# Cosine attention inside an eight-stage kernel: denominators on 32 rows, spread by transfers, two value banks, output bias by GpSimd

## Chip, cores and metric

One core of one Trainium2 chip runs the whole program: TensorE (PE), VectorE (DVE), ScalarE (ACT), GpSimd (POOL), and SyncE (SP), whose queue issues the transfers. All data is float32. The metric is the device time of one execution in microseconds.

## What is computed

The input is 16 sequences of 256 tokens of width 128. Eight stages run one after the other, each adding its output to `x`, which stays on the chip. The change touches the third alone, an attention with 16 heads of width 64, whose queries and keys are normalised to unit length:

```
x = x + attn(layernorm(x))

q, k, v = heads(x @ w_q), heads(k of x @ w_kv), heads(v of x @ w_kv)
q = q / norm(q) * exp(scale)
k = k / norm(k)
attn = softmax(q @ k.T, axis=-1)
out  = (attn @ v) merged over heads
return out @ w_out + b_out
```

The softmax is computed as `exp(s)` first; the sum over the keys (the denominator) divides the result of `exp(s) @ v` afterwards.

## The kernel before

`cosine_attention` works on 64 units `n`: 8 groups (`GROUPS`) of two sequences (4 tiles of 128 tokens, `GT`), times 8 pairs of heads (`PAIRS`). One loop over steps `i` from -8 to 71 is written out by hand for each engine, and every engine works through its own list in order, waiting on semaphores; no scheduler moves anything. In step `i` several units are under way:

- TensorE: first projection of unit `i` (`project`, L772), the sums of squares of unit `i-1` (`norm`, L785, four blocks of 32 rows side by side, in bank `X_BANK`), the scores of unit `i-2` for its first sequence (L798), the value projection (L778), the scores for the second sequence (L798), the second projection of unit `i` (L772), then for unit `i-3` and each of the two sequences the values (L812) and the denominators (L816: `ones` with 64 columns times the summed probabilities, so that each denominator stands on the 64 rows of its head, in `DEN_BANK`). In one step of eight there follows a transposition of the next group's normalised input (`turn_x`), in four of eight the output projection of one tile of the finished group (`project_out`, L826) with its bias as one more matmul (L827). Both use `X_BANK`, whose users `take_x` puts in a row. All three projections share `A_BANK`.
- VectorE: in one step of eight it measures the next group's input (`measure`, L933), in the next one it normalises it (`normalize_x`, L947). In each step: copy of the first projection (`take`, L954), `clamp` of the sums of squares (L960), `normalize` of unit `i-4` (L973: values times reciprocal denominators), copy of the second projection (L954), `unite` (L967, two operations: queries and keys times their inverse norms, both inputs in SBUF), `add_out` (L977).
- ScalarE: logarithm and exponential that make inverse norms (L873, L879), the exponentials of the first sequence (L896), a copy of the projected values (`copy_v`, L886), squares (L869), the exponentials of the second sequence, squares, and at the end the reciprocal denominators of unit `i-3` on 128x512 (`invert_den`, L903 and L905).
- SyncE: the four transfers (L738) that spread the inverse norms of unit `i-1` from 32 rows each to 128; `unite` waits for them.
- GpSimd: adds the two key tiles of the probabilities (L1006) for each sequence of unit `i-2`, as soon as its exponentials are done.

The values of unit `n` may be written when `normalize` has read those of unit `n-1`, since there is one `O_BANK`. `project_out` of a group waits until the last of its units is normalised.

## Time and profile before

| what | us |
|---|---|
| median of three runs | 6543.52 (6542.13 to 6544.08) |
| the profiled execution | 6534.91 |
| its span, from which the trace counts | 6533.1 |
| first projection of the cosine stage to its last output addition | 1020.6 to 1707.2 |
| mean granted TensorE clock over the span | 0.948 of 2.4 GHz |

Shares of the whole span: TensorE busy 91%, VectorE 66%, ScalarE 53%, GpSimd 35%. These are means over eight stages with different limits, so the section of rows below looks at the cosine stage alone, at one group of eight steps and one step of it. In the timeline a line gives start and length in us, engine, line of the kernel, operation and operands; a matmul's records can run into the next one's, so the length of a block on TensorE is read from start to start. What stands in brackets is the idle time ahead of it and what ended that.

### The profile page before, as it was taken

The numbers are of one execution on the slowest core, as the hardware profiler recorded it, in microseconds if no ns is written. First come the engines' busy times: TensorE is split into PE (matmuls) and PEld (weight loads), VectorE is DVE, ScalarE is ACT, GpSimd is POOL, SyncE is SP. The second block draws the span as 40 slices with busy tenths as digits, with TensorE's granted clock in tenths as the row PEclk, the third lists the DMA queues.
The fourth block names the chain that finished last, engine by engine and source line by source line (L and its number), as shares of the span: only waits on it lengthen the run. The fifth ranks groups of instructions, "written<-read, shape, count | busy, mean of one in ns | idle before, by whom it ended". The sixth has DMA issues, their size and how long they took to land.

```text
span 6533.1 us, 129746 instructions
## 1 busy us (share of the span) xinstructions
PE 5913.1 (91%) x51745; PEld 3255.2 (50%) x51745; DVE 4335.4 (66%) x7178; ACT 3443.6 (53%) x5560; POOL 2269.2 (35%) x1589
## 2 busy tenths in 40 slices
PE   7999888999777678998689999999999999999998
PEld 3555554445432224765445555555555555555554
DVE  4656433444278884333778888888878888888885
ACT  3444325666344443434556666666665666666664
POOL 0111101222034442000055555555555555555553
PEclk9999978999778888998899999999999999999998
DMA  5555301222100000000011111111111111111111
GB/s 138 115 116 118 88 0 39 51 50 52 43 5 0 0 0 1 1 0 1 24 33 31 39 43 36 34 47 36 32 43 40 34 40 40 34 37 45 38 36 26
DMA packets 278322, 259.09 MB, mean 40 GB/s; under 512 B 36469, under 2 KB 268950, under 8 KB 277526
## 3 DMA queue, kind: packets, MB, share of 16 engines
q1 hardware_dynamic: 277750, 251.14, 16.6%
q8 instruction: 398, 6.52, 0.4%
q14 instruction: 174, 1.43, 0.1%
HBM read 30.82 MB, written 2.10 MB: 5 GB/s over the span
## 4 chain that ended last, share of the span: by engine, by line
PE 38%; DVE 4%; issue 3%; POOL 3%; ACT 2%; DMA 0%; POOLq 0%; SPq 0%; DVEq 0%; ACTq 0%
PE banks L2222 8%; PE banks L2257 6%; PE banks L2292 5%; PE banks L2277 5%; PE banks L2235 4%; PE banks L2309 3%; PE banks L2331 2%; PE banks L2281 2%; DVE local_probs L2527 2%; PE banks L2242 2%; POOL local_rot L2621 1%; ACT local_probs L2423 1%; POOL local_ssum L2613 1%; DVE local_gate L2552 1%; PE banks L2305 1%
## 5 line engine op out<-in xcount | busy, mean ns | idle before, releaser
L2613 POOL TENSOR_TENSOR local_ssum<-local_sq 128x512 f32<-128x512 f32 x384 | 695.0, 1810 | 2140.9 <-ACT local_sq L2401 2140.7
L2621 POOL TENSOR_TENSOR local_rot<-local_rot,local_inv_all 128x512 f32<-128x512 f32 x768 | 958.8, 1281 | 90.5 <-DMA local_inv_all<-local_inv 90.1
L2222 PE MATMUL banks<-local_y,local_Wqkv 128*128 128x512 f32 x1536 | 821.1, 616 | 64.3 <-ACT local_sq L2401 61.5
L2423 ACT ACTIVATE local_probs<-local_probs,local_npeak 128x1152 f32<-128x1152 f32 x384 | 482.7, 1257 | 353.8 <-DVE local_probs L2527 353.8
L2527 DVE TENSOR_TENSOR local_probs<-banks,band 128x576 f32<-128x576 f32 x768 | 546.2, 753 | 183.4 <-PE banks L2257 178.1
L2507 DVE TENSOR_TENSOR local_rot<-banks,local_rotary_scaled 128x512 f32<-128x512 f32 x768 | 525.8, 685 | 190.0 <-PE banks L2222 184.1
L2401 ACT ACTIVATE local_sq<-banks 128x512 f32<-128x512 f32 x768 | 459.6, 598 | 242.7 <-DVE local_sin L2508 236.0
L2417 ACT COPY local_v<-banks 128x512 f32<-128x512 f32 x384 | 225.3, 587 | 594.7 <-PE banks L2235 594.2
L2514 DVE TENSOR_TENSOR local_rot<-local_rot,local_sin 128x1024 f32<-128x1024 f32 x384 | 502.5, 1308 | 41.1 <-DVE local_sin L2508 1.4
L2257 PEld LDWEIGHTS banks<-local_rot 32*128 32x128 f32 x12288 | 415.4, 185 | 225.1 <-issue 206.2
L2508 DVE TENSOR_TENSOR local_sin<-banks,local_rotary_scaled 128x512 f32<-128x512 f32 x768 | 522.6, 681 | 0.0
L2277 PEld LDWEIGHTS banks<-local_probs,local_v 128*32 128x32 f32 x12288 | 344.8, 110 | 299.8 <-issue 290.3
L2257 PE MATMUL banks<-local_rot 32*128 32x160 f32 (+1 forms) x12288 | 488.6, 295 | 0.0
L1329 POOL TENSOR_TENSOR mamba_seen<-mamba_state,mamba_c_wide 128x1024 f32<-128x1024 f32 x128 | 301.0, 2351 | 474.4 <-DVE mamba_state L1410 474.4
L2277 PE MATMUL banks<-local_probs,local_v 128*32 128x160 f32 (+1 forms) x12288 | 457.5, 289 | 0.5 <-DVE local_oT L2535 0.5
L2222 PEld LDWEIGHTS banks<-local_y,local_Wqkv 128*128 128x128 f32 x1536 | 263.9, 189 | 372.2 <-ACT local_sq L2401 248.9
L1006 POOL TENSOR_TENSOR cosine_summed<-cosine_probs 128x512 f32<-128x512 f32 x128 | 163.0, 1274 | 743.1 <-ACT cosine_probs L896 742.9
L2235 PE MATMUL banks<-local_Wqkv,local_y 128*128 128x512 f32 x768 | 396.0, 597 | 0.0
L2292 PE MATMUL banks<-local_oT,local_Wo 128*128 128x512 f32 x768 | 354.9, 605 | 0.9 <-ACT local_gate L2445 0.9
L1226 PE MATMUL banks<-mamba_seen,ident 128*128 128x512 f32 x512 | 290.0, 694 | 64.4 <-DVE mamba_xs L1417 42.3
L2309 PE MATMUL banks<-local_mlp_z,local_W 128*128 128x512 f32 (+1 forms) x576 | 328.2, 652 | 11.9 <-DVE local_gate L2552 4.2
L487 POOL TENSOR_TENSOR favor_summed<-favor_probs 128x256 f32<-128x256 f32 x128 | 93.1, 727 | 688.0 <-DVE favor_probs L443 688.0
(401 smaller groups left out, 10636.1 us busy)
## 6 DMA issues: line engine op xcount, KB each, us to landing
local_inv_all<-local_inv SPq DMA_DIRECT2D x768, 128.0 KB, 2.7
favor_half_norm_all<-favor_half_norm SPq DMA_DIRECT2D x512, 128.0 KB, 3.0
cosine_inv_all<-cosine_inv SPq DMA_DIRECT2D x256, 128.0 KB, 2.6
favor_rden<-favor_inv SPq DMA_DIRECT2D x256, 64.0 KB, 2.1
local_Wqkv<-in_L_ffn_Wqkv_quads SPq DMA_DIRECT2D x36, 256.0 KB, 2.9
local_Wo<-in_L_ffn_Wo_quads SPq DMA_DIRECT2D x6, 512.0 KB, 4.1
experts_w_W<-in_L_ffn_W SPq DMA_DIRECT2D x1, 2048.0 KB
out<-x SPq DMA_DIRECT2D x8, 256.0 KB, 2.3
```

Source lines behind the costliest of these rows:

```text
L2222: pe.matmul(seqs(banks[:, QK_BANK, :]), Wqkv[:, at:at + P], y_group(g), start=True, stop=True).then_inc(qk_projected, 1)
L2235: pe.matmul(banks[:, V_BANK, :], y[:, 2 * g + tile // ST, at:at + P], Wqkv[:, V_COLUMNS(half)], start=True, stop=True).then_inc(v_projecte ...
L2257: last = pe.matmul(banks[:, S_BANK + r, lo:hi], k[rows_r, half, at:at + P], q[rows_r, half, at:at + hi - lo], start=(half == 0), stop=(hal ...
L2277: last = pe.matmul(banks[rows_r, O_BANK, part * SEQ + at:part * SEQ + to], v[:, G % 2, s * ST + tile, c:c + 32], probs[:, e % 3, r, lo:hi] ...
L2292: last = pe.matmul(banks[:, X_BANK, :], Wo[:, j, :], oT[:, (QUADS * G + j // 2) % (QUADS + 1), j % 2, :], start=(j == 0), stop=(j == 2 * Q ...
L2309: pe.matmul(banks[0:m, X_BANK, :], W1[:, column + lo:column + lo + m], z[:], start=True, stop=True).then_inc(signal, 1)
L2423: act.activation(a, a, ACT.Exp, bias=npeak[:, layer:layer + 1], scale=SCALE).then_inc(exped, 1)
L2507: dve.tensor_tensor(seqs(rot[:, k % ROTATED, half, :]), raw, twice(table[:, m, 0, half, :]), ALU.mult).then_inc(cosined, 1)
L2508: dve.tensor_tensor(seqs(sin[:, m, half, :]), raw, twice(table[:, m, 1, half, :]), ALU.mult).then_inc(sined, 1)
L2527: dve.tensor_tensor(probs[:, e % 3, r:r + 2, :], banks[:, S_BANK + r:S_BANK + r + 2, 0:SCORES], consts["band"].unsqueeze(1).broadcast_to([ ...
L2613: pool.tensor_tensor(ssum[:, n % 2, m, :], sq[:, 0, :], sq[:, 1, :], ALU.add).then_inc(square_summed, 1)
L2621: pool.tensor_tensor(a, a, twice(inv_all[:, n % 2, m, of_seq(s)]), ALU.mult).then_inc(united, 1)
```

## The change

- The denominators come one step later, in the middle of the step behind the value projection, as four blocks of 32 rows (head and sequence) side by side in `X_BANK`. `DEN_BANK` is gone; `O_BANK` becomes two banks that take turns.
- `invert_den` then works on 128x256, between the squares and the exponentials of the second sequence. Four transfers per unit (`send_den`) spread its rows to the 64 rows of each head; `normalize` waits for them and comes a step later.
- The output projection of a group starts a step later. Its bias matmul goes; instead GpSimd adds the bias to the group's four tiles of `x` in one operation per group (`add_bias`), and the bias is loaded on 128 rows.

```diff
-    S_BANK, O_BANK, DEN_BANK, A_BANK, X_BANK = 0, 4, 5, 6, 7
+    S_BANK, O_BANKS, A_BANK, X_BANK = 0, (4, 5), 6, 7
...
-        g, t = divmod(i - PAIRS - 3, PAIRS)
+        g, t = divmod(i - PAIRS - 4, PAIRS)
...
+                def send_den(n):
+                    sp.wait_ge(den_inverted, n + 1)
+                    if n >= 2:
+                        sp.wait_ge(normalized, n - 1)
+                    for q in range(GB):
+                        for r in range(2):
+                            at = 32 * (2 * q + r)
+                            rows = inv_den[at:at + 32, n % 2, :]
+                            source = bass.AP(rows.tensor, rows.offset, [rows.ap[0], [0, 2], rows.ap[-1]])
+                            sp.dma_start(rden[r * HD:(r + 1) * HD, n % 2, of_seq(q)], source).then_inc(den_sent[n % 2], 16)
...
                     if (n := within(i - 1)) is not None:
                         send_inverse(n)
+                    if (n := within(i - 4)) is not None:
+                        send_den(n)
...
-                    pe.wait_ge(probs_summed, 2 * n + s + 1)
                     pe.wait_ge(v_copied, PAIRS * g + j // GT * GT + 2 * s + 2)
-                    if s == 0 and n:
-                        pe.wait_ge(normalized, n)
+                    if s == 0 and n >= 2:
+                        pe.wait_ge(normalized, n - 1)
...
-                    for r in range(2):
-                        rows_r = slice(r * HD, (r + 1) * HD)
-                        last = pe.matmul(banks[rows_r, DEN_BANK, of_seq(s)], consts["ones"][:, 0:HD], summed[:, n % 2, s, r, :],
-                                         start=True, stop=True)
-                    last.then_inc(valued, 1)
...
+                def denominators(n):
+                    pe.wait_ge(probs_summed, 2 * n + 2)
+                    take_x(den_logged, n + 1)
+                    for s in range(GB):
+                        for r in range(2):
+                            c = 2 * s + r
+                            last = pe.matmul(banks[32 * c:32 * c + 32, X_BANK, 0:SEQ], consts["ones"][:, 0:32], summed[:, n % 2, s, r, :],
+                                             start=True, stop=True)
+                    last.then_inc(den_summed, 1)
...
-                    pe.matmul(o, consts["ones"][0:1, 0:P], w["bo"][:], start=False, stop=True).then_inc(out_ready, 1)
...
+                    act.wait_ge(den_summed, n + 1)
+                    if n >= 2:
+                        act.wait_ge(den_sent[n % 2], 64 * (n // 2))
+                    a = inv_den[:, n % 2, :]
+                    act.activation(a, banks[:, X_BANK, 0:SEQ], ACT.Ln).then_inc(den_logged, 1)
                     act.wait_ge(den_logged, n + 1)
-                    act.activation(rden[:], rden[:], ACT.Exp, scale=-1.0).then_inc(rden_ready, 1)
+                    act.activation(a, a, ACT.Exp, scale=-1.0).then_inc(den_inverted, 1)
...
+                def add_bias(g):
+                    pool.wait_ge(normed, GT * (g + 1))
+                    pool.tensor_tensor(tiles(g), tiles(g), w["bo"][:].unsqueeze(1).broadcast_to([P, GT, D]), ALU.add).then_inc(biased, 1)
...
+                    if pair_of(n) == 1:
+                        add_bias(group_of(n))
```

On TensorE, a step with an output projection, from its first projection to its last matmul, before (a name on the left of the arrow is written, those on the right are read):

```order
L772 MATMUL banks<-cosine_xnT,cosine_w_Wqkv 128x512
L785 MATMUL banks<-cosine_sq,heads_of_pair 32x256 x4
L798 MATMUL banks<-cosine_qk 128x256 x4
L778 MATMUL banks<-cosine_w_Wqkv,cosine_xnT 128x512
L798 MATMUL banks<-cosine_qk 128x256 x4
L772 MATMUL banks<-cosine_xnT,cosine_w_Wqkv 128x512
L812 MATMUL banks<-cosine_probs,cosine_v 64x256 x4
L816 MATMUL banks<-cosine_summed,ones 64x256 x2
L812 MATMUL banks<-cosine_probs,cosine_v 64x256 x4
L816 MATMUL banks<-cosine_summed,ones 64x256 x2
L826 MATMUL banks<-cosine_w_Wo,cosine_oT 128x128 x8
L827 MATMUL banks<-cosine_w_bo,ones 128x128
```

The same step now, with the lines of the changed kernel:

```order
L786 MATMUL banks<-cosine_xnT,cosine_w_Wqkv 128x512
L799 MATMUL banks<-cosine_sq,heads_of_pair 32x256 x4
L812 MATMUL banks<-cosine_qk 128x256 x4
L792 MATMUL banks<-cosine_w_Wqkv,cosine_xnT 128x512
L836 MATMUL banks<-cosine_summed,ones 32x256 x4
L812 MATMUL banks<-cosine_qk 128x256 x4
L786 MATMUL banks<-cosine_xnT,cosine_w_Wqkv 128x512
L825 MATMUL banks<-cosine_probs,cosine_v 64x256 x8
L845 MATMUL banks<-cosine_w_Wo,cosine_oT 128x128 x8
```

The two pairs of 64-row matmuls behind the values (L816) and the bias (L827) are gone, and one row of four 32-row matmuls (L836) stands between the value projection and the second scores.

On ScalarE, one whole step before, from the logarithm of the norms:

```order
L873 ACTIVATE cosine_ss<-cosine_ss 128x256
L879 ACTIVATE cosine_inv<-cosine_ss,cosine_up 128x256
L896 ACTIVATE cosine_probs<-banks,cosine_npeak,cosine_peak 128x512 x2
L886 COPY cosine_v<-banks 128x512
L869 ACTIVATE cosine_sq<-cosine_qk 128x512
L896 ACTIVATE cosine_probs<-banks,cosine_npeak,cosine_peak 128x512 x2
L869 ACTIVATE cosine_sq<-cosine_qk 128x512
L903 ACTIVATE cosine_rden<-banks 128x512
L905 ACTIVATE cosine_rden<-cosine_rden 128x512
```

And now:

```order
L895 ACTIVATE cosine_ss<-cosine_ss 128x256
L901 ACTIVATE cosine_inv<-cosine_ss,cosine_up 128x256
L919 ACTIVATE cosine_probs<-banks,cosine_npeak,cosine_peak 128x512 x2
L908 COPY cosine_v<-banks 128x512
L891 ACTIVATE cosine_sq<-cosine_qk 128x512
L927 ACTIVATE cosine_inv_den<-banks 128x256
L929 ACTIVATE cosine_inv_den<-cosine_inv_den 128x256
L919 ACTIVATE cosine_probs<-banks,cosine_npeak,cosine_peak 128x512 x2
L891 ACTIVATE cosine_sq<-cosine_qk 128x512
```

The pair that makes the reciprocals has moved from the end, behind the second squares, to ahead of the second exponentials, and has half the columns.

In GpSimd's row, where there stood nothing but the sums, the bias of a group (L1036) now stands behind the first four sums and then behind every sixteenth: behind the second sum of a group's second pair.

## Rows read from the trace of the kernel before

**Rows 1.** Busy time by stretch: stretch, length, busy us of each engine, clock, DMA.
```profile
core 0 of [0], span 6533.1 us
...
1400.00:1500.00 100.00, 95.84 (x620) 51.06 (x619) 41.14 (x75) 62.84 (x109) 25.25 (x20) 1.00 0.23 53
```

**Rows 2.** Timeline, TensorE, one step: start, us, engine, line, operation, [idle before <-releaser].
```profile
1478.53 1.13 PE L772 MATMUL banks<-cosine_xnT,cosine_w_Wqkv 128*128 128x512 f32 x2
...
1479.58 0.64 PE L785 MATMUL banks<-cosine_sq,heads_of_pair 128*32 128x256 f32 x8
...
1480.15 1.14 PE L798 MATMUL banks<-cosine_qk 64*128 64x256 f32 x8
...
1481.22 1.13 PE L778 MATMUL banks<-cosine_w_Wqkv,cosine_xnT 128*128 128x512 f32 x2
...
1483.57 1.12 PE L772 MATMUL banks<-cosine_xnT,cosine_w_Wqkv 128*128 128x512 f32 x2 [0.16 <-ACT cosine_v L886]
...
1484.63 1.08 PE L812 MATMUL banks<-cosine_probs,cosine_v 128*64 128x256 f32 x8
...
1485.54 0.60 PE L816 MATMUL banks<-cosine_summed,ones 128*64 128x256 f32 x4
...
1485.97 1.03 PE L812 MATMUL banks<-cosine_probs,cosine_v 128*64 128x256 f32 x8
...
1487.37 2.05 PE L826 MATMUL banks<-cosine_w_Wo,cosine_oT 128*128 128x128 f32 x16
...
1489.35 0.48 PE L827 MATMUL banks<-cosine_w_bo,ones 1*128 1x128 f32 x2
```

**Rows 3.** Timeline, TensorE: first projections of steps 0, 1, 2, 3, 6, 0.
```profile
1426.48 1.12 PE L772 MATMUL banks<-cosine_xnT,cosine_w_Wqkv 128*128 128x512 f32 x2
...
1435.86 1.12 PE L772 MATMUL banks<-cosine_xnT,cosine_w_Wqkv 128*128 128x512 f32 x2
...
1446.29 1.12 PE L772 MATMUL banks<-cosine_xnT,cosine_w_Wqkv 128*128 128x512 f32 x2
...
1455.63 1.02 PE L772 MATMUL banks<-cosine_xnT,cosine_w_Wqkv 128*128 128x512 f32 x2
...
1489.76 1.13 PE L772 MATMUL banks<-cosine_xnT,cosine_w_Wqkv 128*128 128x512 f32 x2
...
1509.83 1.13 PE L772 MATMUL banks<-cosine_xnT,cosine_w_Wqkv 128*128 128x512 f32 x2
```

**Rows 4.** Timeline, the other engines in the step of rows 2.
```profile
1479.69 0.69 DVE L954 COPY cosine_qk<-banks 128x512 f32<-128x512 f32 x1 [0.77 <-PE banks L772]
...
1480.30 0.42 DVE L960 TENSOR_SCALAR cosine_ss<-banks 128x256 f32<-128x256 f32 x1
...
1481.61 1.43 ACT L896 ACTIVATE cosine_probs<-banks,cosine_npeak,cosine_peak 128x512 f32<-128x512 f32 x2
1481.73 2.48 SPq L738 DMA_DIRECT2D cosine_inv_all<-cosine_inv  x4
...
1485.46 1.27 POOL L1006 TENSOR_TENSOR cosine_summed<-cosine_probs 128x512 f32<-128x512 f32 x1 [1.07 <-ACT cosine_probs L896]
...
1486.28 1.60 DVE L967 TENSOR_TENSOR cosine_qk<-cosine_qk,cosine_inv_all 128x512 f32<-128x512 f32 x2 [0.86 <-DMA cosine_inv_all<-cosine_inv]
```

**Rows 5.** Timeline, VectorE, in step 1: normalising of the next group, then the clamp.
```profile
1437.60 1.11 DVE L947 TENSOR_SCALAR cosine_xn<-x,cosine_moments,cosine_rstd 128x128 f32<-128x128 f32 x4 [1.21 <-ACT cosine_rstd L856]
...
1439.23 0.41 DVE L960 TENSOR_SCALAR cosine_ss<-banks 128x256 f32<-128x256 f32 x1
```

**Rows 6.** Line L967, the unite: duration ns min/median/max; idle before it (us, times).
```profile
L967 DVE TENSOR_TENSOR cosine_qk<-cosine_qk,cosine_inv_all x128: 676/689/1104, 1038.2 to 1681.5; 128x512 f32<-128x512 f32 x128
...
  DMA cosine_inv_all<-cosine_inv: 73.4, 64
```

**Rows 7.** Line L2613, GpSimd's sum in the local stage: duration ns min/median/max.
```profile
L2613 POOL TENSOR_TENSOR local_ssum<-local_sq x384: 1262/1752/2270, 3275.2 to 6443.6; 128x512 f32<-128x512 f32 x192
```

**Rows 8.** Line L205, spread of the denominators in the favor stage: transfers to landing.
```profile
DMA to landing us min/median/max: 2.0/2.1/3.4
```

More of the change, by code:

```diff
@@ L811, in values @@
                             rows_r, c = slice(r * HD, (r + 1) * HD), (2 * j + r) * HD
-                            pe.matmul(banks[rows_r, O_BANK, of_seq(s)], v[:, g % 2, s * ST + tile, c:c + HD], probs[:, n % 2, s, r, tile, :],
-                                      start=(tile == 0), stop=(tile == ST - 1))
-                    for r in range(2):
-                        rows_r = slice(r * HD, (r + 1) * HD)
-                        last = pe.matmul(banks[rows_r, DEN_BANK, of_seq(s)], consts["ones"][:, 0:HD], summed[:, n % 2, s, r, :],
-                                         start=True, stop=True)
-                    last.then_inc(valued, 1)
+                            last = pe.matmul(banks[rows_r, O_BANKS[n % 2], of_seq(s)], v[:, g % 2, s * ST + tile, c:c + HD],
+                                             probs[:, n % 2, s, r, tile, :], start=(tile == 0), stop=(tile == ST - 1))
+                    if s == GB - 1:
+                        last.then_inc(valued, 1)
+                def denominators(n):
[7 more added lines that the diff above has]
+                    last.then_inc(den_summed, 1)
                 def project_out(tile):
@@ L823, in project_out @@
                     take_x(added, tile + 1)
-                    o = banks[:, X_BANK, 0:P]
                     for j in range(PAIRS):
-                        pe.matmul(o, oT[:, (PAIRS * g + j) % OUTS, t * P:(t + 1) * P], w["Wo"][:, j, :], start=(j == 0), stop=False)
-                    pe.matmul(o, consts["ones"][0:1, 0:P], w["bo"][:], start=False, stop=True).then_inc(out_ready, 1)
+                        last = pe.matmul(banks[:, X_BANK, 0:P], oT[:, (PAIRS * g + j) % OUTS, t * P:(t + 1) * P], w["Wo"][:, j, :],
+                                         start=(j == 0), stop=(j == PAIRS - 1))
+                    last.then_inc(out_ready, 1)
                 for i in range(FIRST, LAST + 1):
@@ L837, in _ @@
                         project_v(i)
+                    if (n := within(i - 4)) is not None:
+                        denominators(n)
                     if (n := within(i - 2)) is not None:
@@ L919, in _ @@
                         square(i, 0)
+                    if (n := within(i - 4)) is not None:
+                        invert_den(n)
                     if (n := within(i - 2)) is not None:
@@ L923, in _ @@
                         square(i, 1)
-                    if (n := within(i - 3)) is not None:
-                        invert_den(n)
                     if (g := group_at(i, 2 - PAIRS)) is not None:
@@ L969, in normalize @@
                 def normalize(n):
-                    dve.wait_ge(rden_ready, n + 1)
+                    dve.wait_ge(den_sent[n % 2], 64 * (n // 2 + 1))
                     if n >= OUTS:
                         dve.wait_ge(out_ready, GT * (group_of(n - OUTS) + 1))
-                    dve.tensor_tensor(oT[:, n % OUTS, :], banks[:, O_BANK, :], rden[:], ALU.mult).then_inc(normalized, 1)
+                    dve.tensor_tensor(oT[:, n % OUTS, :], banks[:, O_BANKS[n % 2], :], rden[:, n % 2, :], ALU.mult).then_inc(normalized, 1)
                 def add_out(tile):
                     dve.wait_ge(out_ready, tile + 1)
+                    dve.wait_ge(biased, tile // GT + 1)
                     dve.tensor_tensor(x[:, tile, :], x[:, tile, :], banks[:, X_BANK, 0:P], ALU.add).then_inc(added, 1)
@@ L990, in _ @@
                         clamp(n)
-                    if (n := within(i - 4)) is not None:
+                    if (n := within(i - 5)) is not None:
                         normalize(n)
@@ L1011, in _ @@
                         sum_probs(n, s)
-        restart(nc, [*first, *norms, *sems, *inv_sent])
+                    if pair_of(n) == 1:
+                        add_bias(group_of(n))
+        restart(nc, [*first, *norms, *sems, *inv_sent, *den_sent])
 def int4_linear(nc, x, banks, consts, w):
@@ L2747, in weights @@
         cosine.add("Wo", [P, PAIRS, D], t[f + "w_out"].rearrange("(j p) d -> p j d", p=P))
-        cosine.add("bo", [1, D], row(t[f + "b_out"]))
+        cosine.add("bo", [P, D], t[f + "b_out"].partition_broadcast(P))
         cosine.add("scale", [P, H], t[f + "scale"].rearrange("a h b c -> (a h b c)").partition_broadcast(P))
```

19 lines of the change are left out of this document (9 added, 10 removed).

## Prediction

> **What bounds the kernel now.** Only the cosine stage changes, some 690 us of the 6533.1 us span. I read first the table by stretches [rows 1]: in 100 us of the stage's middle TensorE (PE) is busy 95.84 us and its granted clock is 1.00, the upper level of 2.4 GHz. So PE's own chain is the first candidate, and the timeline of one step must say where it waits [rows 2]. From the start of the step's first projection (L772; I call this moment P): norms at +1.05, score of the first sequence +1.62, value projection (L778) +2.69, second projection +5.04, values +6.10, output projection (L826) +8.84, bias (L827) +10.82, next P +11.23. All of it is PE work except before the second projection: L778 to L772 takes 2.35, of which 1.05 is the value projection (a projection is 1.05, as at the step's start) and 1.07 the second score (as the first: L798 to L778), so 0.23 is a wait. The row puts 0.16 of it on ScalarE's (ACT's) L886. A step without an output tile is 11.23 - 2.39 = 8.84.
>
> I number the steps of a group 0 to 7 from the one in which VectorE (DVE) measures the next group. The starts of P [rows 3] give 9.38, 10.43, 9.34, then 34.13 for steps 3 to 5 and 20.07 for 6 and 7, 83.35 a group. Step 2 is 8.84 and 0.50 for four transposes. Steps 0 and 1 are longer because the measuring and normalising of the next group stand on DVE ahead of its copy (L954), and so delay everything that the clamp (L960) starts.
>
> That leads to the second chain, round DVE [rows 4]: copy at 1479.69, clamp 0.61 later, two activations on ACT, four transfers on SP, then the unite (L967), which ends at 1486.28 + 1.60 = 1487.88, 7.58 after the clamp. Only then does DVE come to the next step's copy. Round trip 0.61 + 7.58 = 8.19: under 8.84 today, so PE leads, but with 0.65 to spare.
>
> **What PE saves.** Two pairs of ones-matmuls go, 0.43 each from the L816 to the L812 behind it [rows 2]: -0.86. A block of four 32-row matmuls comes behind the value projection. The norm block (L785) has the same form and the same neighbours: 0.57 from its start to the score's [rows 2]. The nearest dearer block on PE is a projection, 1.05; I take 0.57 and keep both. That block sits where PE waited 0.23, so the wait goes. The bias matmul goes from 32 tiles, 0.41 each (1489.35 to 1489.76) [rows 2, 3]. So a step is 8.32 without an output tile (8.84 - 0.86 + 0.57 - 0.23) and 10.30 with one. If PE led everywhere this were 64 x 0.52 + 32 x 0.41 = 46 us, and more in steps 1 and 3, where ACT's end-of-step work stood in the way.
>
> **What moves on ACT, SP and DVE.** The reciprocal moves from the end of ACT's step to between square and second exponential, on 256 columns instead of 512. Such a pair already runs in this step, L873 and L879: from the clamp's end (1480.30 + 0.42) to the first L896 at 1481.61 is 0.89 with the hop [rows 4]. The new one lacks L879's extra operand, so between 0.70 and 0.86; I take 0.75. Ahead of the clamp ACT idles anyway, so this itself hides; but the second exponential ends 0.75 later, and GpSimd (POOL) starts its second sum 0.75 later: 1485.46 + 0.75 = 1486.21, against 1486.28 for the unite [rows 4]. **They now meet.** Today the sum ends at 1486.73 and the unite 1.15 after it. The unite's two operations are 0.676 us at best and up to 1.104 [rows 6], 1.60 together in [rows 4]: what is lost is the overlap with the sum. POOL loses likewise when it comes second: the local stage's sum of the same shape takes 1.752 in the median against 1.262 [rows 7]. So with the sum at 1486.21 to 1487.48 the unite ends at 1488.63, 8.33 after the clamp instead of 7.58. If the unite wins the start, the sum runs between its two halves and the end is the same within 0.1.
>
> The Trainium skill, "SBUF — State Buffer", section "Who interferes with whom", says that a VectorE instruction with two SBUF inputs and a GpSimd instruction that reads SBUF exclude each other, and that the one issued first keeps the shared port for the whole instruction. The 1.104 against 0.676 and the 1.752 against 1.262 agree; by that rule alone the sum below stands as it is, and without it the step would be PE's 8.32.
>
> The round trip is then 0.61 + 8.33 = 8.94, more than PE's 8.32. Steps without an output tile change hands, to DVE. By carry I mean how long after the next P the unite ends. The copy starts at the carry or at +1.16, the clamp 0.61 later (at +1.77 or later), the second projection 3.27 after the clamp (1480.30 to 1483.57) or at PE's own +5.38, the step ends 2.94 behind that.
> - Step 0 (behind a long step, no carry; clamp +2.31 from measuring, as today: 9.38 - 8.84 = 0.54 late): 5.58 + 2.94 = 8.52. Carry 2.31 + 8.33 - 8.52 = 2.12.
> - Step 1: normalising to clamp is 1.63 [rows 5], so clamp 3.75, step 9.96, carry 2.12.
> - Step 2: clamp 2.73, step 8.94 + 0.50 = 9.44, carry 1.62.
> - Step 3: clamp 2.23, step 8.44, carry 2.12. Step 4: clamp 2.73, 8.94 + 1.98 = 10.92, carry 0.14.
> - Steps 5 to 7: 10.30 each, led by PE.
>
> Together 78.18, against 83.35: **-5.17 a group**, -31.0 for groups 1 to 6. The last group, which measures nothing, goes from 4 x 8.84 + 4 x 11.23 = 80.3 to 8.32 + 8.60 + 2 x 8.94 + 10.92 + 3 x 10.30 = 76.6: -3.7. The first has no output tiles and runs its short steps at 8.94 instead of 8.84: +0.5 with the carry into the next. At the end four serial tiles lose their bias (-1.6) and the last reciprocal has to cross SP (+0.6): -1, between -2 and +3.
>
> Additions with cover. SP's four new transfers take 2.48 to issue by the existing burst's row [rows 4]; from the reciprocal's end near +6.3 to +8.8, and the next burst is due at 3.20 behind the next P, so nothing queues behind them. They land 2.1 us after issue in the favor stage, 3.4 at most [rows 8]: with the last issued near +8.2, at about +10.3, which is when the next step's normalising is due (+2.1 in it); a late one delays only that, and oT is wanted at +8.3. The two value banks and the wait of L973 cost nothing. GpSimd's bias (8 operations of the sum's 1.27) follows its sum in step 3; where it slips between the two halves of the unite, step 4 is 1.09 longer: 0 to 8.7 in all. I take 4.3, since the sum today catches one half of the unite and not both. Late landings: the unite waits 73.4 us for 64 transfers [rows 6], 1.15 each where the regular step shows 0.86 [rows 4], 18 us of lateness that today's slack takes up. Now half the steps have none, but there the sum already blocks 0.75: I charge 2, between 0 and 9. **Sum** -31.0 - 3.7 + 0.5 - 1 + 4.3 + 2 = -29. The profiled execution took 6534.9 (span 6533.1), 8.6 under the median of 6543.5; I carry the difference over: **6514**, 6510 to 6519 by the bias alone.
>
> **Rivals.**
> *PE leads everywhere.* If the unite gets the port twice ahead of the sum, it ends 5.98 + 2 x 0.676 = 7.33 after the clamp; the round trip, 7.94, is under 8.32. Steps 0 to 3 are 8.52, 8.96, 8.82, 8.32, a group 75.8, the gain 45.2 + 5.8 + 2.5 + 1 less 4 for late landings: 50, so 6493. For it: the two start within 0.1 us, and my 0.75 is an estimate. Against: in [rows 4] the overlap was always paid by the one that came later, and the second half of the unite comes later than the waiting sum.
> *The denominators cost PE more than they free.* At 1.05 instead of 0.57, long steps are 10.78; short ones hide it behind DVE. 32 x 0.48 = 15 back: 6530, within 0.2%. Against it stands the norm block's row.
> *Slower: the inverse's transfers queue behind the new ones.* If each step's four inverses land one whole burst (2.48) later, the unite ends at 5.98 + 2.48 + 1.35 = 9.8 after the clamp. Each us over 8.33 costs some four short steps in each of eight groups, 33 us: +48, less the 29, gives 6562. It decides from a landing about 2 us later than today's. For it: one transfer ring serves both, and single landings are late already. Against: SP reaches the new burst after the old one, and has 2.7 us left before the next.
>
> **How the numbers follow.** Forecast, unite and sum in each other's way: 0.63. PE leads: 0.22. Costlier denominators or the like, within 0.2% (13 us, about what a measurement of this kernel can tell from no change): 0.09. Slower: 0.06. Faster is 0.85 with the first two. The range runs from under the second case, 6488, to the third, 6530.
>
> **What would show it.** Starts of P 8.4 to 9 us apart in steps 2 and 3 and 10.3 in steps 5 to 7; the second sum and the unite overlapping at their starts, the unite's pair nearer 2.3 than 1.6; scores waiting for the unite in steps 1 to 4; no wait for L886; the 32-row block 0.57 from start to next. Wrong if short steps are 8.32 (second case), or the unite waits for its transfers beyond 6 us after the clamp.

## Result: 0.9965 of the time, and what the profile shows after

The changed kernel takes **6520.84 us** (median of 5, 6515.65 to 6522.74) against 6544.08 (5 runs, 6542.13 to 6545.66; the 6543.52 that the forecast started from is the median of the first three): ratio **0.9965** (95% interval 0.9952 to 0.9977), a small gain, but clear of 1. The forecast was 6514, range 6488 to 6530.

The execution profiled after has a span of 6520.8 us. From the cosine stage's first projection to the first instruction of the next stage (`int_rowmax` on VectorE) the time fell from 702.0 us (1020.6 to 1722.65) to 671.4 (1022.0 to 1693.36). The last and longest stage, `local`, whose code is the same in both, rose: from the first projection of its first group of four units to its last, 3174.7 us before, 3189.6 after. (The expectations below take the local stage over a longer stretch, 3302 and 3319 us.) So the two profiled executions differ by 12.3 us, where the stage alone had fallen by 30.6: from the local stage's first projection to the end of the program 17.2 came back, and the cosine stage began 1.3 later. The medians differ by 23.2; the execution profiled before lay 9 us under its median, the one after 2 above it.

The table by stretches, after, where [rows 1] stand for before (PE busy, PEld, DVE, ACT, POOL, clock):

```profile
1400.00:1500.00 100.00, 95.21 (x642) 46.61 (x640) 50.97 (x91) 60.55 (x118) 27.05 (x21) 1.00 0.34 80
```

TensorE is as busy as before, but more steps fit into the stretch. One step with an output tile in the timeline of TensorE, after, where [rows 2] stand for before; the last row is the next P:

```profile
1475.20 1.02 PE L786 MATMUL banks<-cosine_xnT,cosine_w_Wqkv 128*128 128x512 f32 x2
1476.16 0.64 PE L799 MATMUL banks<-cosine_sq,heads_of_pair 128*32 128x256 f32 x8
1476.73 1.14 PE L812 MATMUL banks<-cosine_qk 64*128 64x256 f32 x8
1477.79 1.12 PE L792 MATMUL banks<-cosine_w_Wqkv,cosine_xnT 128*128 128x512 f32 x2
1478.85 0.64 PE L836 MATMUL banks<-cosine_summed,ones 128*32 128x256 f32 x8
1479.42 1.13 PE L812 MATMUL banks<-cosine_qk 64*128 64x256 f32 x8
1480.48 1.13 PE L786 MATMUL banks<-cosine_xnT,cosine_w_Wqkv 128*128 128x512 f32 x2
1481.54 1.95 PE L825 MATMUL banks<-cosine_probs,cosine_v 128*64 128x256 f32 x16
1483.41 2.05 PE L845 MATMUL banks<-cosine_w_Wo,cosine_oT 128*128 128x128 f32 x16
1485.30 1.02 PE L786 MATMUL banks<-cosine_xnT,cosine_w_Wqkv 128*128 128x512 f32 x2
```

The 32-row block is 0.57 from start to next (1478.85 to 1479.42) and the wait of 0.23 ahead of the second projection is gone (the second score now takes 1.06 to it). The step is 10.10 instead of 11.23.

Now the other chain. The timeline after of two short steps, 2 and 3 of a group: GpSimd's second sum and bias, VectorE's unite, and the next P, copy and score behind the second one:

```profile
1512.10 1.27 POOL L1031 TENSOR_TENSOR cosine_summed<-cosine_probs 128x512 f32<-128x512 f32 x1 [1.79 <-ACT cosine_probs L919]
...
1512.26 2.26 DVE L991 TENSOR_TENSOR cosine_qk<-cosine_qk,cosine_inv_all 128x512 f32<-128x512 f32 x2 [0.89 <-DMA cosine_inv_all<-cosine_inv]
...
1520.92 1.27 POOL L1031 TENSOR_TENSOR cosine_summed<-cosine_probs 128x512 f32<-128x512 f32 x1 [1.79 <-ACT cosine_probs L919]
...
1521.06 3.36 DVE L991 TENSOR_TENSOR cosine_qk<-cosine_qk,cosine_inv_all 128x512 f32<-128x512 f32 x2 [0.87 <-DMA cosine_inv_all<-cosine_inv]
...
1521.27 1.13 PE L786 MATMUL banks<-cosine_xnT,cosine_w_Wqkv 128*128 128x512 f32 x2
...
1522.14 1.72 POOL L1036 TENSOR_TENSOR x<-x,cosine_w_bo 128x512 f32<-128x512 f32 x1
...
1524.34 0.68 DVE L978 COPY cosine_qk<-banks 128x512 f32<-128x512 f32 x1
...
1524.47 1.13 PE L812 MATMUL banks<-cosine_qk 64*128 64x256 f32 x8 [1.50 <-DVE cosine_qk L991]
```

The sum starts 0.16 and 0.14 ahead of the unite, and the unite's pair takes 2.26 where [rows 4] had 1.60. In step 3 the bias takes the port between the unite's halves: the pair takes 3.36, VectorE comes to the next copy 3.07 behind P, and the scores wait 1.50. The line of the unite, after, where [rows 6] stand for before:

```profile
L991 DVE TENSOR_TENSOR cosine_qk<-cosine_qk,cosine_inv_all x128: 677/693/1791, 1039.6 to 1647.9; 128x512 f32<-128x512 f32 x128
...
  DMA cosine_inv_all<-cosine_inv: 66.6, 64
...
  PEld banks L812: 41.2, 35
  PE banks L812: 24.1, 30
```

The longest half grows from 1104 to 1791 ns, and scores wait for it (30 times, 24.1 us, where it was 2 times and 3.8 us before), as the forecast wanted. The stage's end, after, on the engines that matter there. I call the time behind the last P the drain: no new unit starts in it, and the engines wait for each other in turn.

```profile
1648.60 1.13 PE L812 MATMUL banks<-cosine_qk 64*128 64x256 f32 x8 [3.01 <-DVE cosine_qk L991]
...
1655.98 0.69 DVE L997 TENSOR_TENSOR cosine_oT<-banks,cosine_rden 128x512 f32<-128x512 f32 x1 [6.15 <-DMA cosine_rden<-cosine_inv_den]
...
1656.82 3.00 PE L825 MATMUL banks<-cosine_probs,cosine_v 128*64 128x256 f32 x16 [3.00 <-DVE cosine_oT L997]
...
1659.75 1.08 PE L836 MATMUL banks<-cosine_summed,ones 128*32 128x256 f32 x8
...
1665.76 0.69 DVE L997 TENSOR_TENSOR cosine_oT<-banks,cosine_rden 128x512 f32<-128x512 f32 x1 [6.33 <-DMA cosine_rden<-cosine_inv_den]
```

Unit 63's values (1656.82) wait for the normalised unit 61, whose spread denominators come only behind scores that wait for the last unite; the last denominators are summed at 1659.75 and the last unit is normalised at 1665.76, 36.1 us behind the last P. Before, it was 1694.89, 30.1 behind it.

Term by term, in us (starts of P; the end is `int_rowmax`):

| part | forecast | measured |
|---|---|---|
| first group | +0.5 | -0.6 |
| groups 1 to 6, with bias slips and late landings | -31.0 + 6.3 | -30.6 |
| last group | -3.7 | -4.0 |
| rest of the drain | -1 | +4.6 |
| cosine stage | -29 | -30.6 |
| local stage | 0 | +14.9 |

(The 6.3 holds the slips and landings of all eight groups. A group is counted with all of its eight steps; the last one's eighth is 8.84 before and 10.10 after, so of the drain, 57.84 before and 63.72 after, 49.0 and 53.6 are left for its row here.)

### The profile page after: what moved, and what is told of

Its sections match the earlier page's. It is cut to its first block, busy times and chain, and to the rows that moved or that the text cites. A ratio compares the mean times of both kernels' runs of the same rounds, so it can differ in the third digit from the quotient of the medians.

```text
span 6520.8 us, 129965 instructions
## 1 busy us (share of the span) xinstructions
PE 5878.9 (90%) x51681; PEld 3219.8 (49%) x51681; DVE 4384.8 (67%) x7178; ACT 3402.6 (52%) x5560; POOL 2289.2 (35%) x1597
## 4 chain that ended last, share of the span: by engine, by line
PE 33%; issue 5%; DVE 5%; POOL 5%; ACT 2%; DMA 0%; POOLq 0%; DVEq 0%; SPq 0%; ACTq 0%
PE banks L2254 7%; PE banks L2289 6%; PE banks L2324 5%; PE banks L2309 4%; PE banks L2267 3%; PE banks L2341 3%; DVE local_probs L2559 2%; POOL local_rot L2653 2%; POOL local_ssum L2645 2%; PE banks L2363 2%; PE banks L2313 2%; PE banks L2274 1%; ACT local_probs L2455 1%; DVE local_gate L2584 1%; DVE local_sin L2540 1%
## 5 line engine op out<-in xcount | busy, mean ns | idle before, releaser
L1258 PE MATMUL banks<-mamba_seen,ident 128*128 128x512 f32 x512 | 289.2, 693 | 64.8 <-DVE mamba_xs L1449 42.3
```

## The experiments

All against the kernel before, measured beside each; "stage" and "local" are the two stretches named above, in the profiled execution.

| kernel | median us | ratio (95%) | stage | local |
|---|---|---|---|---|
| before, its profiled execution | 6544.08 | | 702.0 | 3174.7 |
| changed kernel | 6520.84 | 0.9965 (0.9952 to 0.9977) | 671.4 | 3189.6 |
| before, once more | 6536.15 | 0.9997 (0.9988 to 1.0006) | 703.8 | 3177.3 |
| bias in step 5 | 6513.91 | 0.9964 (0.9951 to 0.9977) | 665.4 | 3187.3 |
| second sum behind the unite | 6497.25 | 0.9941 (0.9928 to 0.9955) | 652.4 | 3187.5 |
| bias as a matmul again | 6519.82 | 0.997 (0.9959 to 0.9981) | 683.5 | 3180.3 |
| changed, 32 small matmuls | 6511.02 | 0.9957 (0.9943 to 0.997) | 670.7 | 3181.1 |
| before, 32 small matmuls | 6546.12 | 1.0008 (0.9999 to 1.0017) | 704.5 | 3187.3 |
| sum behind unite and normalising | 6491.47 | 0.9928 (0.9913 to 0.9943) | 648.8 | 3184.3 |
| that, with matmuls and drain order | 6480.94 | 0.9909 (0.9896 to 0.9923) | 645.1 | 3179.6 |
| reciprocals behind the exponentials | 6504.03 | 0.9944 (0.9931 to 0.9958) | 661.1 | 3187.4 |
| that, bias behind a first sum, matmuls | 6495.75 | 0.9928 (0.9914 to 0.9941) | 655.0 | 3180.8 |

**The kernel before, once more.** No edit.

> The kernel before, profiled once more, to see what of the difference between the two profiles is the change's. In the pair at hand the cosine stage (its first projection to the first instruction of the int4 stage) went from 702.0 to 671.4 us, while the local stage, whose code is the same in both, went from 3302 to 3319 us. Theory A, the local stage has a pace of its own in each execution: the cosine stage comes out at 702.0 within 0.5 again, the local stage away from 3302 by more than 3 us. Theory B, the change lengthens the local stage: it comes out at 3302 within 1 again.

The whole shows no difference. The two stretches came out 1.8 and 2.6 us longer than in the first profile, so neither theory was met to the letter (A wanted the stage within 0.5, B the local stage within 1). They give the scatter of such a reading, 2 to 3 us, and the 14.9 above lies far outside it.

**The bias two steps later.**

```diff
-                    if pair_of(n) == 1:
+                    if pair_of(n) == 3:
                         add_bias(group_of(n))
```

> The changed kernel, with GpSimd's bias placed behind the sums of a group's fourth pair instead of its second, so in step 5, a long step, instead of step 3. Theory 'the shared port goes by turns' (the bias slips between the two halves of the unite): step 4 falls from 11.77 to 10.70, all other steps stay, the unite in step 3 ends 8.30 after the clamp instead of 9.36; seven or eight groups, so the cosine stage falls from 671.4 to about 663. Rival 'TensorE's long step is simply dearer behind step 3' (output projection of the group's first tile waits for something else): step 4 stays at 11.77.

Step 4 fell from 11.77 to 10.71 and step 6 rose from 10.10 to 10.44, since the bias now splits the unite of step 5, which ends 9.38 after its clamp and so makes the step behind it longer. So one slip costs step 4 1.06, and it had happened in every group, not in half of them. The stage is 665.4, 2.4 more than expected, which is what step 6 lost.

**The second sum behind the unite.**

```diff
+                    if s == GB - 1 and n + 1 < N:
+                        pool.wait_ge(unit, 2 * n + 4)
                     pool.tensor_tensor(summed[:, n % 2, s], ...
```

> The changed kernel, with one wait more on GpSimd: the second sum of a unit waits for the unite of the next unit, so that the two no longer meet. Theory 'DVE's round trip with the port lost to the sum leads the short steps': the unite ends 7.35 after the clamp instead of 8.30, round trip 7.96, below TensorE's 8.22; steps 0 to 3 fall from 8.47, 9.84, 9.33, 8.32 to 8.47, 8.9, 8.7, 8.2, step 4 from 11.77 to 10.1, the first group's from 8.82 to 8.22; the cosine stage falls from 671.4 to about 645. Rival 'TensorE leads the short steps, the meeting is beside the path': the steps stay within 0.1, stage 671 or more. Rival 'the landing of the inverse norms is what is late': the unite still ends past 8 after the clamp.

The unite takes 1.29 and ends 7.2 to 7.4 after the clamp where no landing is late; steps 2 and 3 are 8.81 and 8.21, led by TensorE: the first rival's case, made to happen. The stage loses 19 us more (26 expected). Not all of it is the sum: GpSimd's bias stands behind this sum, so it now comes behind the unite as well, and step 4 falls from 11.77 to 10.20; the experiment before puts the slip alone at 1.06 a group, some 8 of the 19. Step 1 did not fall as expected (9.84 before, 9.83 now), and its timeline says why:

```profile
1482.19 1.29 DVE L991 TENSOR_TENSOR cosine_qk<-cosine_qk,cosine_inv_all 128x512 f32<-128x512 f32 x2 [0.84 <-DMA cosine_inv_all<-cosine_inv]
...
1482.43 1.12 PE L786 MATMUL banks<-cosine_xnT,cosine_w_Wqkv 128*128 128x512 f32 x2
...
1483.41 2.12 DVE L971 TENSOR_SCALAR cosine_xn<-x,cosine_moments,cosine_rstd 128x128 f32<-128x128 f32 x4
...
1483.66 1.28 POOL L1033 TENSOR_TENSOR cosine_summed<-cosine_probs 128x512 f32<-128x512 f32 x1 [3.34 <-DVE cosine_qk L991]
...
1485.45 0.68 DVE L978 COPY cosine_qk<-banks 128x512 f32<-128x512 f32 x1
```

The sum now falls into VectorE's normalising (L971 here, L947 before), which takes 2.12 for 1.11 in [rows 5], though it has one input of full size.

**The bias as a matmul again**, GpSimd's operation taken out.

```diff
-                    last.then_inc(out_ready, 1)
+                    pe.matmul(banks[:, X_BANK, 0:P], consts["ones"][0:1, 0:P], w["bo"][0:1, :], start=False, stop=True).then_inc(out_ready, 1)
...
-                    if pair_of(n) == 1:
-                        add_bias(group_of(n))
```

> The changed kernel with the bias part undone: the bias is a matmul again and GpSimd's add and its wait are gone. Theory: long steps go from 10.10 to 10.70 (the matmul cost 0.41 and a weight load of the next projection that it kept from starting, 0.1 ahead and 0.1 behind it), step 4 from 11.77 to 11.3 (without the bias between the halves of the unite, 1.07 less), so the stage is 32 x 0.6 = 19 longer and 8 x 1.07 = 9 shorter: about 682. Rival (the bias matmul's price is its 0.41 from start to start alone): long steps 10.5, stage 676.

Its timeline of TensorE shows what the bias costs:

```profile
1488.91 2.05 PE L845 MATMUL banks<-cosine_w_Wo,cosine_oT 128*128 128x128 f32 x16
1490.89 0.48 PE L847 MATMUL banks<-cosine_w_bo,ones 1*128 1x128 f32 x2
1491.31 1.12 PE L786 MATMUL banks<-cosine_xnT,cosine_w_Wqkv 128*128 128x512 f32 x2
```

From the output projection's start to the next P 2.40, against 1.89 without it, and the next P's norms come at +1.05 instead of +0.96: long steps 10.71 for 10.10, so 0.61 a tile. The stage is 12.1 us longer. Yet the whole is not slower than the changed kernel: the local stage gives 9.3 back. This raised the question of the next two.

**Does TensorE's instruction stream shift the local stage?** What the last kernel shares with the one before, and the changed one does not, is the count of TensorE's matmuls ahead of the local stage: 32 more. So 32 small ones were put, in two kernels, where TensorE waits for the stage's first input.

```diff
+                for _ in range(32):
+                    pe.matmul(banks[0:32, S_BANK, 0:32], consts["ones"][:, 0:32], consts["ones"][:, 0:32], start=True, stop=True)
                 for i in range(FIRST, LAST + 1):
```

In the changed kernel:

> The changed kernel with 32 small matmuls (32x32, results never read) put ahead of TensorE's list of the cosine stage, where TensorE waits 6.5 us for the first normalised input. Theory A (the local stage, whose code is the same in all kernels, is slow or fast by where TensorE's instruction fetches fall in a group of it; the change takes 32 matmuls from the stream ahead of it, the bias matmuls): with 32 put back, the local stage's slow groups (66.4 to 67.7 us instead of 65.8) leave groups 2 to 18 and 37 to 46 and come to 19 to 36, as in the kernel before; the stage falls from 3319 to 3303-3309 us, the whole from 6520.8 to about 6509. Rival B (the 256 further transfers, or GpSimd's and VectorE's instructions, shift it): the slow groups stay where they are, 3319 us, the whole 6521 to 6523.

In the kernel before:

> The kernel before with the same 32 small matmuls ahead of TensorE's list of the cosine stage, nothing else changed. Theory A: TensorE's stream is shifted by as much as the removed bias matmuls shift it (the pattern repeats after about twice as many), so the local stage takes the pattern of the changed kernel, slow groups 2 to 18 and 37 to 46, 3313 to 3319 us instead of 3302 to 3305; the whole 6553 instead of 6544. Rival B: pattern and times of the kernel before, 6544 to 6546.

The local stage works through 48 groups of four units. A group takes 65.8 us or, when it is long, 66 to 67.7; every eighth takes 2 to 4 us more in all kernels. The long groups are 19 to 36 in the kernel before, and 2 to 18 and 37 to 46 in the changed one. This pattern went over both ways. Each table by stretches below has groups 3 to 7 and 41 to 46 of the local stage. Before:

```profile
3456.72:3785.49 328.77, 324.95 (x3791) 175.03 (x3790) 267.73 (x381) 207.99 (x336) 176.79 (x126) 1.00 0.16 38
...
5983.06:6377.92 394.86, 392.28 (x4565) 211.40 (x4564) 323.90 (x461) 249.56 (x403) 213.03 (x151) 1.00 0.16 38
```

After:

```profile
3430.62:3764.74 334.12, 325.30 (x3792) 175.00 (x3791) 272.44 (x381) 208.32 (x336) 180.31 (x127) 1.00 0.16 37
...
5961.35:6362.63 401.28, 392.63 (x4565) 211.36 (x4564) 328.89 (x461) 250.01 (x403) 216.51 (x151) 1.00 0.16 37
```

After, with 32 matmuls more:

```profile
3423.94:3752.70 328.76, 324.94 (x3791) 175.02 (x3790) 267.72 (x381) 207.88 (x336) 176.51 (x126) 1.00 0.16 38
...
5957.34:6351.87 394.53, 392.29 (x4566) 211.41 (x4564) 323.44 (x461) 249.47 (x403) 212.54 (x151) 1.00 0.16 38
```

Before, with 32 matmuls more:

```profile
3465.61:3799.75 334.14, 325.17 (x3791) 174.96 (x3790) 272.45 (x381) 208.26 (x336) 180.12 (x126) 1.00 0.16 37
...
5995.57:6394.91 399.34, 392.57 (x4566) 211.39 (x4564) 328.78 (x461) 249.77 (x403) 216.35 (x150) 1.00 0.16 37
```

The same work on TensorE (some 325 us in the first stretch) takes 328.8 or 334.1; the granted clock is at its upper level in all of them. Over the whole stage the six profiled executions with as many TensorE matmuls ahead as before take 3174.7 to 3181.1, mean 3179.0, the six others (32 fewer or 32 more) 3184.3 to 3189.6, mean 3187.2: 8.3 us. The filled kernel before lost less in all than expected (5.6 us by the medians, 1.0008 with 1 inside the interval); the pattern decides here, not the total.

**The second sum behind the normalising too**, on top of the kernel with the sum behind the unite.

```diff
+                        if pair_of(n) == 6 and group_of(n) + 2 < GROUPS:
+                            pool.wait_ge(normed, GT * (group_of(n) + 3))
```

> The kernel in which GpSimd's second sum waits for the unite, with one more wait: in step 0 of a group the second sum also waits until VectorE has normalised the group after next (line L971, step 1). Theory: step 1 was 9.84 us there since the sum, 7.4 to 8.7 us behind step 0's clamp, holds up VectorE's normalisation and with it the clamp (3.64 us after P); with the sum behind it the clamp comes about 2.7 after P and step 1 takes 8.85 to 8.9: -0.95 in seven groups, -6.5, stage 652.4 to 646, whole 6497 to 6490.5. Rival: the sum then meets step 1's copies or its own unite instead, step 1 stays at 9.8, the whole at 6497.

Step 1 went from 9.83 to 8.87 (medians over groups 1 to 6) and the whole to 6491.47, about as expected. That the whole agrees is luck, though: the stage fell by 3.5 instead of 6.5 (groups 1 to 6 gave 5.3, with a late landing here and there, and the drain took 1.8 back), and the local stage, which the edit does not touch, was 3.3 shorter in the profiled execution.

**That with the 32 matmuls and a reordered drain**: in the last steps TensorE sums the denominators ahead of the scores, and ScalarE inverts them ahead of the exponentials.

```diff
+                    late = i > N
+                    if late and (n := within(i - 4)) is not None:
+                        denominators(n)
                     if (n := within(i - 2)) is not None:
                         score(n, 0)
```

> The former with the 32 small matmuls, and with the denominators and their inversion ahead of the scores and exponentials in the last four steps (65 to 67). Theory: the stage's drain falls by about 3 us, since values of unit 63 wait for the normalised unit 61, whose denominators no longer stand behind scores that wait for the unite; and the local stage goes to the pattern of the kernel before (-10). Stage 643, local 3303 to 3309, whole 6477. Rival: the drain is bound by the exponentials of unit 63, which now come later, and stays; and the local stage stays at 3313 to 3319: 6490.

The best kernel of these, **6480.94 us, 0.9909** of the one before. The drain fell by 1.5 us (64.8 to 63.2), not 3: the last unit is normalised 33.95 behind the last P instead of 36.7 in the former kernel, but what follows it took 29.3 instead of 28.1. The local stage has the pattern of before. The first group fell by 4.2, which no expectation had: the 32 matmuls stand in TensorE's idle time ahead of it, and the granted clock of that group went from 0.91 to 1.00. The same 5 us from the first P on, in the changed kernel and in that with 32 matmuls, each from its table by stretches:

```profile
1022.00:1027.00 5.00, 4.09 (x4) 0.94 (x4) 0.69 (x1) 0.09 (x1) 0.00 (x0) 0.50 0.00 0
```

```profile
1018.40:1023.40 5.00, 3.35 (x6) 0.88 (x6) 0.82 (x2) 1.11 (x2) 0.00 (x0) 1.00 0.00 0
```

Ahead of the first the engine had stood idle for 6.5 us and then run four transpositions, ahead of the second it had run the small matmuls as well: the lower level of 1.2 GHz against the upper of 2.4. But the kernel before, filled, kept its first group at 71.0 with 0.91 for 0.85, and the last kernel below, filled as well, has 0.90, as kernels without the matmuls also have (0.85 or 0.91), so this gain is not certain.

**Reciprocals behind the second exponentials.** The cause, one link further up: is it ScalarE's new order that brings sum and unite together?

```diff
-                    if (n := within(i - 4)) is not None:
-                        invert_den(n)
                     if (n := within(i - 2)) is not None:
                         exp(n, 1)
+                    if (n := within(i - 4)) is not None:
+                        invert_den(n)
```

> The changed kernel with one thing moved: ScalarE makes the reciprocal denominators behind the second exponentials instead of ahead of them, nothing else. Theory (the reciprocals ahead of the second exponentials make GpSimd's second sum 0.75 us later, and only so does it meet the unite): the sum ends before or with the unite's start again, the unite ends about 7.6 us after the clamp instead of 8.30, the round trip is 8.2 and TensorE leads in steps 2 and 3: 8.81 and 8.2 to 8.3 instead of 9.33 and 8.32, step 1 about 9.6, step 4 about 11.0, a group 76.4 instead of 78.03, the stage 671.4 to 659, the whole about 6509. The spread of the denominators lands a microsecond later, which nobody waits for, since VectorE is idle between the clamp and its second copy. Rival: the unite is held by its transfers, which now share their ring with the new ones, and not by the sum: it stays at 8.3, the stage at 671, the whole at 6521.

Its timeline, sum and unite in step 0 of a group:

```profile
1402.64 1.27 POOL L1031 TENSOR_TENSOR cosine_summed<-cosine_probs 128x512 f32<-128x512 f32 x1 [1.07 <-ACT cosine_probs L919]
...
1403.47 1.60 DVE L991 TENSOR_TENSOR cosine_qk<-cosine_qk,cosine_inv_all 128x512 f32<-128x512 f32 x2 [0.87 <-DMA cosine_inv_all<-cosine_inv]
```

The sum starts 0.83 ahead of the unite, as in [rows 4], the unite takes 1.60 again and, without a late landing and without the bias, ends 7.57 to 7.59 after the clamp in steps 0, 1, 2 and 4 and 7.67 to 7.69 in steps 5 to 7. Steps 1 to 4 are 9.13, 8.81, 8.21 and 10.84, the stage 661.1 (659 expected): the groups gave 15, and the drain took 5.2 back (68.9 for 63.7), mostly since the last unit is normalised 40.7 behind the last P instead of 36.1. The wait for the transfers is the 0.87 that it was, so the rival falls.

**That, with the bias behind the first sum of step 5, and the 32 matmuls.**

```diff
                         sum_probs(n, s)
-                    if pair_of(n) == 1:
-                        add_bias(group_of(n))
+                        if pair_of(n) == 3 and s == 0:
+                            add_bias(group_of(n))
```

> The former, with GpSimd's bias behind the first sum of a group's fourth pair (step 5) instead of behind the second sum of its second pair (step 3), and with the 32 small matmuls ahead of TensorE's list. Theory: behind the first sum VectorE has nothing to do that the bias could block, so step 4 falls from about 11 to 10.1 to 10.2 and no other step rises: the stage 659 to 652; the local stage has the pattern of the kernel before, -9: the whole about 6493. Rival: the bias delays the second sum of its step, which then meets the unite (one of eight steps, 0.7 to 1.1 us, hidden behind a step with an output tile or not): stage 655 to 659, the whole 6497 to 6500.

Step 4 fell to 10.20 and steps 5 to 7 stayed at 10.10, so the bias then costs the steps nothing. The stage, 655.0 (652 expected), stands 6.1 under the last kernel; what it lacks against the best one is 6.8 in the drain (70.0 here and 63.2 there) and 3.5 in the first group.

## Why the prediction was right in size, and where its steps missed

**Right.** TensorE's saving by step: the ones that went, the block at 0.57 and, in long steps, the end of the wait ahead of the second projection came as worked out (in steps 0 and 1 0.2 to 0.4 of waiting for L908 is left); a short step led by TensorE is 8.21 (8.32 forecast). The reciprocal pair takes 0.74 (1634.95 to 1635.69 in the timeline after) of the 0.75 taken. The unite ends 8.30 after the clamp (8.33 forecast) in nearly every regular step: sum and unite do meet, and moving either apart (second sum later, or ScalarE's order back) gives TensorE the lead in steps 2 and 3. One sign was put too low: starts of P "8.4 to 9 us apart in steps 2 and 3" leaves out the 0.50 for step 2's transposes, which the sum itself has. The measured steps (medians of groups 1 to 6) are

```
step          0     1     2     3      4      5 to 7
forecast    8.52  9.96  9.44  8.44  10.92   10.30 each   sum 78.18
measured    8.47  9.84  9.33  8.33  11.77   10.10 each   sum 78.04
```

The slower rival (inverses queued behind the new transfers) did not come: the unite still waits 0.8 to 0.9 in steps 0 to 4 where no landing is late, and the new transfers land in 2.1 us at the median. Costlier denominators did not come either. Late landings, charged at 2, cost 2.7 in groups 1 to 6 (470.9 against six times 78.04).

**Missed: the bias matmul, 0.41.** It is 0.61: its own 0.42, 0.09 behind the projection ahead of it and some 0.1 at the next step's first projection. The forecast took the time from the bias's start to the next P alone. This is 0.2 in each of 32 long steps, some 6 us more gain than forecast.

**Missed: the bias slip, "I take 4.3".** It slipped between the halves in every group: 1.06 x 8 = 8.5, the upper end of the bound (8.7). The reason given for half, that today's sum catches only one half of the unite, was about another operation: the bias stands right behind a sum that has just blocked the first half, so it is always waiting when that half ends.

**Missed: the drain, "-1, between -2 and +3".** It was +4.6. The step counted the four serial tiles and one crossing of SP. It left out that normalising is now a step later everywhere, and that in the drain such a step is a serial round through TensorE, ScalarE, SP and VectorE, with the scores' wait for the unite in between. In these 63.7 us the granted clock is 0.83 in the mean, so the last values take 3.00 us where a step has 1.95. The last unit is normalised 6.0 later (36.1 for 30.1 behind the last P). The size scatters: this row is 49.0 here, but 50.9 and 51.5 in the two other profiles of the kernel before (once more, and filled), and 53.5 and 54.8 in two others that drain as the changed kernel does (bias in step 5, 32 matmuls), so the drain is 2 to 6 us longer. The reordered kernel shows that part of it can be had back (2.7 us at the last normalised unit, against the kernel that it was made from).

**Missed: "Only the cosine stage changes".** The three misses go both ways (-6, +4 and +6), some -5 come from short steps a tenth shorter and a first group that gained, and the stage came out at -30.6 against -29: that the sum is so close is in part luck. What stands between 6514 and 6520.8 is the local stage, which the forecast put at nothing: 8.3 us by the means of the twelve profiled executions and 14.9 between these two. With the 32 matmuls, which turn the local stage's pattern back, the changed kernel takes 6511.0.

## What the runs showed of the hardware

*A waiting GpSimd operation gets in between two VectorE operations.* In step 3 of all eight groups the bias came between the two halves of the unite, which stand back to back: the halves take 1.69 and 1.75 us in the step shown (the 3.36), and each ends 0.55 behind the GpSimd operation that was ahead of it, so an operation in progress is finished first. The Trainium skill, "SBUF — State Buffer", section "Who interferes with whom", has whoever issues first hold the shared pair for the whole instruction; the 1.79 us half agrees (it starts 0.03 behind a sum of 1.27 and ends 0.55 behind that sum's end). The same section of the Trainium skill has `tensor_scalar` among the operations that can take it; the 2.12 for L971 agrees.

*Transfers land later beside an instruction fetch, and the local stage's pace follows the instruction stream.* The trace's DMA view has a queue of instruction fetches, after:

```profile
q8 instruction: 397, 6.50, 0.4%
```

These are 16 KB each, one for some 260 of TensorE's 103,000 records; that they are TensorE's is inferred from these counts (the changed kernel with 32 matmuls more has 398). Nearly every group of the local stage has six of them, and they move through a group slowly: in the kernel before, the last one ahead of a group's start is 2.0 us ahead in group 3, 7.9 in group 21, and 1.6 again in group 36. The long groups come and go with them, half a cycle (some 18 of 36 groups) shifted by the 32 matmuls, whose loads and matmuls stand as 128 records, about half of 260. In the local stage each unit spreads inverse norms by transfers. From the end of ScalarE's `local_inv` to GpSimd's first use of them:

```
median us (units)     no q8 fetch in the 2.6 us behind     a fetch there
before                4.82 (114)                           5.39 (78)
after                 4.83 (114)                           5.46 (78)
```

The other ten profiled executions give 4.82 or 4.83 and 5.33 to 5.43. To the landing of the transfers alone it is 4.61 without and 5.32 with a fetch before, 4.62 and 5.40 after. Groups with such a fetch behind their last unit's inverse tend to be the long ones: after, of groups 3 to 46 without every eighth, 21 with it take 66.7 us in the median and 18 without it 65.8; before, 14 take 66.5 and 25 take 65.8. (The second unit is hit in much the same groups, so which of the two counts is not shown.) The timeline after, the start of a long group (67.1 us, fetch 8.4 ahead of it) and of a short one (65.7, fetch 4.6 ahead); they start at 3630.92 and 5227.68:

```profile
3629.98 2.06 DVE L2546 TENSOR_TENSOR local_rot<-local_rot,local_sin 128x1024 f32<-128x1024 f32 x1
...
3630.91 2.26 POOL L2645 TENSOR_TENSOR local_ssum<-local_sq 128x512 f32<-128x512 f32 x1
...
3633.45 0.64 PE L2274 MATMUL banks<-local_ssum,local_heads 128*32 128x256 f32 x8 [0.66 <-DVE local_gate L2584]
...
5226.75 1.42 DVE L2546 TENSOR_TENSOR local_rot<-local_rot,local_sin 128x1024 f32<-128x1024 f32 x1
...
5227.36 1.94 POOL L2645 TENSOR_TENSOR local_ssum<-local_sq 128x512 f32<-128x512 f32 x1 [0.27 <-ACT local_sq L2433]
...
5229.62 0.64 PE L2274 MATMUL banks<-local_ssum,local_heads 128*32 128x256 f32 x8
```

GpSimd's chain comes later, meets VectorE's operation, both take longer, and TensorE's L2274 starts 2.53 instead of 1.94 behind the group's start. That TensorE's instruction stream shifts the pattern is shown by the two kernels with 32 matmuls; that the single fetch delays the single transfer, and this the group, is read from the medians, and no run moved one fetch alone. The Trainium skill, "DMA: Bandwidth & Descriptors", section "Queues, rings and completion order", has each DMA engine take turns between its queues by whole packets, which a 16 KB fetch among small packets would fit; no run here shows the order of packets.

## What to carry to other kernels

Where two engines share a port, a saving on a third that moves one of them by under a microsecond can be paid back there; look at who starts within a microsecond of whom, and order the two by a wait (here worth 19 us of a stage, some 8 of them because the bias behind the sum was moved along with it). A one-off operation goes where the other engine has nothing to do, not behind an operation that is itself in conflict. And an edit that changes the number of instructions can move an untouched stage by a fraction of a per cent (here 8 of 3180 us), so compare the stages apart before the total is explained.
